# Attention with exponentials taken keys first in four query quarters, and a feed-forward stage that takes its global maxima without diagonal matrices

**Profiler page.** How to read it: one execution, slowest core, us unless ns; L and a number is a source line. 1 busy time by engine, 2 the same in 40 slices (tenths; PEclk the granted TensorE clock), 3 DMA queues, 4 the chain that set the end, 5 groups by cost and what they waited for, 6 DMA issues and landing times.

```text
span 327.8 us, 6256 instructions
## 1 busy us (share of the span) xinstructions
PE 283.1 (86%) x2454; PEld 210.3 (64%) x2461; DVE 257.1 (78%) x521; ACT 187.5 (57%) x306; POOL 128.0 (39%) x140
## 2 busy tenths in 40 slices
PE   7798888678999699549989997989999998899993
PEld 6574877667988344216668486557677775677771
DVE  3697798999798759897779889569799899865651
ACT  1258798595110358352169466297577884757650
POOL 2048899719901100000206534011566353344352
PEclk9999999999999999987999999999999999999998
DMA  6606448300001910000000000000000000010001
GB/s 211 250 2 158 92 131 211 73 2 2 4 0 35 404 76 0 0 2 0 1 0 2 0 3 0 2 0 0 3 0 0 0 3 0 0 34 1 0 0 32
DMA packets 9252, 14.21 MB, mean 43 GB/s; under 512 B 923, under 2 KB 8379, under 8 KB 8840
## 3 DMA queue, kind: packets, MB, share of 16 engines
q1 hardware_dynamic: 9224, 13.82, 13.9%
HBM read 13.21 MB, written 0.61 MB: 42 GB/s over the span
## 4 chain that ended last, share of the span: by engine, by line
DVE 32%; PE 26%; issue 15%; POOL 14%; ACT 10%; DMA 2%; POOLq 0%; SPq 0%; DVEq 0%; ACTq 0%
DVE hidl L1235 5%; POOL work L277 4%; DVE gmx L1041 3%; PE ps L608 3%; POOL hidl L1655 3%; PE ps L619 3%; PE ps L502 3%; POOL yT L1676 2%; DVE xn L823 2%; DVE work L277 2%; ACT work L1294 2%; DMA maski<-in_mask_row 2%; PE ps L632 2%; PE ps L373 2%; ACT steps L1357 1%
## 5 line engine op out<-in xcount | busy, mean ns | idle before, releaser
L1491 ACT ACTIVATE steps<-ps,p 128x512 f32<-128x512 f32 x64 | 43.9, 695 | 19.5 <-PE ps L712 14.4
L502 PE MATMUL ps<-tabs,steps 128*128 128x64 bf16 (+1 forms) x1200 | 43.9, 198 | 9.6 <-ACT steps L1357 3.8
L1235 DVE TENSOR_TENSOR hidl<-steps,hidh 128x512 fp32r<-128x512 f32 x48 | 38.7, 827 | 17.1 <-ACT hidh L1294 16.7
L502 PEld LDWEIGHTS ps<-tabs,steps 128*128 128x128 bf16 x1200 | 42.6, 98 | 11.5 <-issue 6.0
L1655 POOL TENSOR_TENSOR hidl<-steps,hidh 128x512 fp32r<-128x512 f32 x16 | 20.6, 1288 | 64.8 <-DVE hidh L1229 64.8
L1294 ACT COPY work<-ps 77x512 f32<-77x512 f32 (+1 forms) x58 | 32.1, 580 | 21.7 <-PE ps L619 9.7
L1542 POOL TENSOR_TENSOR rstd<-var,mhalf 128x4 f32<-128x4 f32 x8 | 8.1, 1014 | 74.4 <-DVE var L817 74.3
L373 PE MATMUL ps<-wsel,identb 128*128 128x512 bf16 x90 | 24.8, 412 | 6.6 <-DVE gmx L1041 6.3
L733 PE MATMUL ps<-hidh,w2h 128*128 128x512 f32 x64 | 27.0, 422 | 1.7 <-POOL hidl L1655 0.8
L1357 ACT ACTIVATE steps<-work,p 128x1024 bf16<-128x1024 int8 x24 | 27.0, 1150 | 1.3 <-DMA work<-places 1.3
L1294 ACT COPY xT<-ps 128x512 f32<-128x512 f32 (+1 forms) x11 | 6.0, 546 | 37.3 <-PE ps L367 20.1
(11 more groups left out here) (226 smaller groups left out, 627.3 us busy)
## 6 DMA issues: line engine op xcount, KB each, us to landing
work<-in_w SPq DMA_DIRECT2D x2, 2048.0 KB, 10.1
work<-places SPq DMA_DIRECT2D x8, 240.0 KB, 4.1
p<-in_pack SPq DMA_DIRECT2D x1, 1184.0 KB, 10.6
work<-places SPq DMA_DIRECT2D x4, 192.0 KB, 4.4
sel<-in_sel SPq DMA_DIRECT2D x1, 640.0 KB, 8.2
work<-places SPq DMA_DIRECT2D x4, 160.0 KB, 3.0
p<-in_pack SPq DMA_DIRECT2D x1, 602.0 KB, 5.1
work<-places SPq DMA_DIRECT2D x4, 144.0 KB, 4.0
```

The lines of the kernel that those rows point to most:

```text
L502: ins = mm(ps[:, 4 + q, (o * HO + h0) * 32:(o * HO + h1) * 32], steps[:, u % 2, t, o, q * P:q * P + P], tabs[:, b, part, at * 32:(at + h1 ...
L1235: v.tensor_tensor(hidl[:, n % 2, j, :], hid[:, j, :], hidh[:, n % 2, j, :].bitcast(F32), ALU.subtract).then_inc(hid_l, 1)
L1491: s.activation(hid[:, j, :], bank(3 + m % 4 if m % 4 < 3 else 0), ACT.Gelu, bias=f2("b1")[:, e * EJ + j:e * EJ + j + 1]).then_inc(h_sb, 1)
```

**Starting point.**

| quantity | value |
|---|---|
| time, median of 3 | 328.86 us |
| the profiled execution's own time | 329.62 us |
| its span | 327.8 us |
| TensorE busy | 283.1 us, 86% |
| VectorE busy | 257.1 us, 78% |
| ScalarE busy | 187.5 us, 57% |
| GpSimd busy | 128.0 us, 39% |
| mean granted TensorE clock | 0.986 |

**Task.**

```python
x = x + _L0_xattn_ref(...)                      # sampled cross-attention, 5 places a head
x = x + _L0_ffn_ref(_layernorm(x), ...)         # quantised feed-forward
x = x + _L1_xattn_ref(_layernorm(x), ctx, ...)  # attention over 77 keys, 16 heads of 8
x = x + _L1_ffn_ref(_layernorm(x), ...)         # 8 experts, the best 2 of them

def act_qdq(x):                                 # five of them in _L0_ffn_ref
    qmax = 2.0 ** 15 - 1.0
    scale = jnp.maximum(jnp.max(jnp.abs(x)) / qmax, 1e-12)   # over the whole tensor
    return jnp.clip(jnp.round(x / scale), -qmax - 1.0, qmax) * scale
...
x = act_qdq(x)
up = act_qdq(x @ lpbq_dequant(w_up).T)
gate = act_qdq(x @ lpbq_dequant(w_gate).T)
sig = fixed_qdq_u16(jax.nn.sigmoid(gate))
gate = act_qdq(gate * sig)
return act_qdq(gate * up) @ lpbq_dequant(w_down).T
...
scores = jnp.einsum('nhld,nhmd->nhlm', Q, K) / sqrt(8)       # _L1_xattn_ref
A = jax.nn.softmax(scores, axis=-1)
ctx = jnp.einsum('nhlm,nhmd->nhld', A, V)
return ctx.reshape(N, L, 128) @ W_fc.T
```

**Modification.**

- Quantised stage: a maximum's column is broadcast as the stationary operand against the identity, so the product with the identity is gone; factors between the scales are folded into lower bounds and later factors; ScalarE rounds gate chunks 4 and 5, which VectorE did as one pair; the last rounding goes in six chunks of 512, with ScalarE's first step on five of them.
- Attention: queries and keys are split into a high and a low part in fp32r, stacked on 96 partitions (high-high, low-high, high-low) for four heads at a time; 32 further partitions hold the row maxima and a -1 mask. Query-first scores now serve only to find the maxima. A second product, keys first, gives shifted scores already transposed, and ScalarE's exponential writes the probabilities from PSUM to where the values matmul reads them. Work goes in four quarters of 256 queries; the values of one quarter run under the next.
- ScalarE, not VectorE, copies the values; GpSimd makes both parts of the 12 weight blocks. The stacked keys are made by GpSimd in the first layer, after 12 more transfers.

```diff
 def global_max(n, b):
-    pe.wait_ge(max_diag, n + 1)
-    mm(ps[:, b, 0:P], ones, diag[:], start=True, stop=True).then_inc(max_ps, 1)
+    pe.wait_ge(max_col, n + 1)
+    mm(ps[:, b, 0:P], gm[:, n, 0:1].broadcast_to([P, P]), ident, start=True, stop=True).then_inc(max_ps, 1)
 def scale_start(n, parts):
-    link(v.tensor_reduce(gm[:, n, 0:1], parts, AX.X, ALU.max))
-    v.tensor_scalar(diag[:], ident, gm[:, n, 0:1], None, ALU.mult).then_inc(max_diag, 1)
+    v.tensor_reduce(gm[:, n, 0:1], parts, AX.X, ALU.max).then_inc(max_col, 1)
...
-for k0, k1 in ((0, 1), (1, 2), (2, 4), (4, 6)):
+for k0, k1 in ((0, 1), (1, 2), (2, 4)):
     v.tensor_scalar(chunks(GATE, k0, k1).bitcast(I32), ...)
+gate_round(5)                      # ScalarE
 sigmoid(0)
 for k in range(1, CH):
+    if k == 4:
+        gate_round(4)
     sigmoid(k)
...
-    for j0, j1 in ((0, 1), (1, FJ)):
-        r = chunk_row(RES, 0, j0, j1)
-        link(v.tensor_scalar(r, r, gm[:, 4, 4:5], ROUND, ALU.mult, ALU.add))
-        v.tensor_scalar(r, r, ROUND, gm[:, 4, 2:3], ALU.subtract, ALU.mult).then_inc(rq_dve, 1)
-    r = chunk_row(RES, 1, 0, FJ)
+    r = chunk_row(RES, 0, 0, 1)
+    link(v.tensor_scalar(r, r, gm[:, 4, 3:4], ROUND, ALU.mult, ALU.add))
+    for i in range(2 * FJ):
+        r = chunk_row(RES, i // FJ, i % FJ, i % FJ + 1)
+        if i:
+            dve.wait_ge(rt_act, i)
+        v.tensor_scalar(r, r, ROUND, gm[:, 4, 4:5], ALU.subtract, ALU.mult).then_inc(rq_dve, 1)
...
-def probs_T(u):
-    pe.wait_ge(p_exp, u + 1)
-    ...
-            ins = tr(ps[0:M, 4 + g, j * P:j * P + P], pr[:, u % 4, SCB * g + j, :], ident)
+def stack(c, i, g0=0, g1=4):
+    for g in range(g0, g1):
+        ins = mm(ps[0:ROWS, STACK_BANKS[c][g], :], pick[:, i, g, :], (q_high, q_low)[i][c][:],
+                 start=(i == 0), stop=(i == 1))
+def tops_T(r):
+    pe.wait_ge(top_split, r + 1)
+    for i in range(2):
+        ins = mm(ps[ROWS:P, 5, at:at + P], top_rows[:, i, :, :]..., ident, start=True, stop=True)
+def shifted_T(r, p):
+    if p in (0, 2):
+        pe.wait_ge(top_sb, 2 * r + p // 2 + 1)
+    if n >= 2:
+        pe.wait_ge(p_exp, n - 1)
+    for i in range(2):
+        ins = mm(ps[0:M, 4 + p % 2, i * 256:i * 256 + 256], k_stack[:, g, b, (j + i) * M:(j + i + 1) * M],
+                 q_stack[b][:, g, r % 2 * 256:r % 2 * 256 + 256], start=True, stop=True)
...
-    link(v.tensor_reduce(top, s4, AX.X, ALU.max))
-    v.tensor_tensor(pr..., s4, top..., ALU.subtract).then_inc(s_read, 1)
+    v.tensor_reduce(top..., s4, AX.X, ALU.max).then_inc(s_read, 1)
...
+for r in QUARTERS:                 # VectorE
+    split_tops(r)
+    if r + 1 < len(QUARTERS):
+        tops(4 * r + 4)
+    place_tops(r)
+    if r + 1 < len(QUARTERS):
+        for u in (5, 6, 7):
+            tops(4 * r + u)
+    if r == 3:
+        row_stats(0)
+    if r:
+        normalise(r - 1, 0)
+        normalise(r - 1, 1)
+    if r == 2:
+        add_half(0)
+    if r == 3:
+        normed(3, 0)
...
+for r in QUARTERS:                 # ScalarE
+    for p in range(PAIR):
+        exp1(r, p)                 # reads PSUM, writes the probabilities, scale=RSQ
+        if r and p == 1:
+            values_copy(r - 1, 0)
+        if r and p == 3:
+            values_copy(r - 1, 1)
+        if r == 2 and p == 6:
+            copy_context(0)
...
+for i in range(EARLY):             # GpSimd
+    g.tensor_copy(high, whole).then_inc(split_p, 1)
+    g.tensor_tensor(low, whole, high.bitcast(F32), ALU.subtract).then_inc(split_l, 1)
```

More of the change, by code:

```diff
@@ L50 @@
 HT = 2 * NT
+ROWS = 3 * SCB * HD
+QUARTERS = range(NT // 2)
+PAIR = H // 2
 SYM = (0, 1, 2)
@@ L158, in build @@
         ffn = work[:, 0:4 * FJ * T].rearrange("p (a n) -> p a n", a=4)
-        pT = work[0:M, 0:H * S].rearrange("p (h q) -> p h q", h=H)
+        probs = work[0:M, 0:H * S].rearrange("p (u h q) -> p u h q", u=2, h=H)
         w2 = work[:, 12288:16384].rearrange("p (e d) -> p e d", d=D)
@@ L168, in build @@
         w2l = split_over("w2l", [P, E * EJ, D], work_at + 4 * 12288)
-        hidh = split_over("hidh", [P, 2, EJ, 512], work_at)
-        hidl = split_over("hidl", [P, 2, EJ, 512], work_at + 4 * 4096)
+        hidh = [split_over(f"hidh{i}", [P, EJ, 512], work_at + 4 * 4096 * i) for i in range(2)]
+        hidl = [split_over(f"hidl{i}", [P, EJ, 512], work_at + 4 * (4096 * i + 2048)) for i in range(2)]
+        top_rows = split_over("top_split", [P, 2, 2, H], rows_at)
+        kx_at, k_high_at, k_low_at = coef_at, coef_at + 2496, coef_at + 3136
+        kx = nc.alloc_sbuf_tensor_at("kx", [P, H // SCB, B * M], F32, offset=kx_at)
+        k_high = split_over("k_high", [P, B * M], k_high_at)
+        k_low = split_over("k_low", [P, B * M], k_low_at)
+        pick = split_over("pick", [P, 2, H // SCB, ROWS], coef_at)
+        k_stack = split_over("k_stack", [P, H // SCB, B, SCB * M], sel_at)
+        q_stack = [split_over(f"q_stack{i}", [P, H // SCB, 512], at) for i, at in enumerate((steps_at, qT_at + 4 * T))]
+        q_high = [split_over(f"q_high{i}", [P, 512], at) for i, at in enumerate((prod_at, qT_at))]
+        q_low = [split_over(f"q_low{i}", [P, 512], at + 4 * 512) for i, at in enumerate((prod_at, qT_at))]
         xTh = split_over("xTh", [P, T], qT_at)
@@ L348, in _ @@
             fetch(2)
+            sp.wait_ge(k_split, 2)
+            heads = SCB * HD
+            for g in range(H // SCB):
+                for i, part in enumerate((k_high, k_high, k_low)):
+                    sp.dma_start(kx[heads * i:heads * i + heads, g, :],
+                                 part[heads * g:heads * g + heads, :].bitcast(F32)).then_inc(kx_in, 16)
             sp.wait_ge(cT_ps, 3)
@@ L589, in queries @@
             def queries(c):
-                rows_to_T(2, c, 6)
-                if c == 0:
-                    keep_warm(2, identb[:], warm)
                 pe.wait_ge(xT_sb, 4 + c + 1)
                 if c == 1:
[L596 to L599, removed]
+                    pe.wait_ge(q_low_done, 1)
+                mm(bank(7), f2("wq1"), xT[:, c * 512:c * 512 + 512], start=True, stop=True).then_inc(q_ps, 1)
+            def stack(c, i, g0=0, g1=4):
+                for g in range(g0, g1):
+                    if i == 0 and c == 1 and g == 0:
+                        pe.wait_ge(stack_act, 1)
+                    if i == 0 and c == 1 and g == 1:
+                        pe.wait_ge(stack_dve, 1)
+                    ins = mm(ps[0:ROWS, STACK_BANKS[c][g], :], pick[:, i, g, :], (q_high, q_low)[i][c][:],
+                             start=(i == 0), stop=(i == 1))
+                    if i == 1:
+                        ins.then_inc(stack_ps, 1)
             def scores(u):
                 t, hf = u // 2, u % 2
+                if u == 0 or u == 1:
+                    pe.wait_ge(stack_act, hf + 1)
+                    pe.wait_ge(stack_dve, hf + 1)
+                if u == HT // 2:
+                    pe.wait_ge(stack_act, 6)
                 if u >= 2:
@@ L606, in scores @@
                 for g in range(2):
-                    h = 8 * hf + SCB * g
-                    ins = mm(ps[:, 2 * hf + g, 0:SCB * M], qT[:, t * P:t * P + P],
-                             k1b[:, t // QT, h:h + SCB, :].rearrange("p h m -> p (h m)"), start=True, stop=True)
+                    ins = mm(ps[:, 2 * hf + g, 0:SCB * M], q_stack[t // QT][0:ROWS, 2 * hf + g, (t % QT) * P:(t % QT) * P + P],
+                             k_stack[0:ROWS, 2 * hf + g, t // QT, :], start=True, stop=True)
                 ins.then_inc(s_ps, 1)
-            def probs_T(u):
-                pe.wait_ge(p_exp, u + 1)
[L614 to L618, removed]
-                        ins = tr(ps[0:M, 4 + g, j * P:j * P + P], pr[:, u % 4, SCB * g + j, :], ident)
-                    ins.then_inc(pT_ps, 1)
@@ L622, in values @@
[L622 to L633, removed]
+            def tops_T(r):
+                pe.wait_ge(top_split, r + 1)
+                for i in range(2):
+                    at = (r % 2 * 2 + i) * P
+                    ins = mm(ps[ROWS:P, 5, at:at + P], top_rows[:, i, :, :].rearrange("p i h -> p (i h)").bitcast(F32), ident,
+                             start=True, stop=True)
+                ins.then_inc(top_ps, 1)
@@ new lines, in values @@
+            def values(r, g):
+                b = r // 2
+                pe.wait_ge(p_exp, PAIR * r + 2 * g + 2)
+                if r == 0 and g == 0:
+                    pe.wait_ge(v1_one, 1)
+                    pe.wait_ge(stack_act, 6)
+                if r and g % 2 == 0:
+                    pe.wait_ge(c1_row, 2 * (r - 1) + g // 2 + 1)
+                if r == 2 and g == 0:
+                    pe.wait_ge(c1T_sb, 1)
+                if r == 2 and g == 2:
+                    pe.wait_ge(xres1, 1)
+                for j in range(4):
+                    h = 4 * g + j
+                    ins = mm(ps[32 * j:32 * j + 32, 6 + g // 2, g % 2 * 256:g % 2 * 256 + 256], v1[:, b, 32 * h:32 * h + 32],
```

(168 more changed lines are left out.)

169 lines of the change are left out of this document (85 added, 84 removed).

**Outcome.** Slower: a run takes 2.1% more time than it did.

The kernel after takes 338.56 us (median of 4 runs, 334.56 to 344.4), the one before 328.8 us beside it. The ratio is 1.0209, with a 95% interval of 1.0142 to 1.0277: slower by 2.1%. The ratios in this document leave out runs that lie over 1.5% above the fastest of their kernel, here the 344.4 us; the medians as they stand are 3.0% apart. Forecast were 315.5 us and a range of 309 to 321.5. The profiled execution took 337.99 us, its span is 336.2 us, its mean granted TensorE clock 0.947 (before: 0.986). 25 runs of the kernel before, taken beside the experiments, lie between 328.3 and 332.89 us; the four of after spread further, and their order nearly follows the mean clock: 334.56 us at 0.960, 337.99 at 0.947, 339.12 at 0.951, 344.4 at 0.915.

The account below looks back on a forecast made before the run. The prediction took ScalarE, at 25.1 us, to pace the attention loop instead of TensorE. Gains of 8.5 (attention), 2.8 (quantised stage) and 2 (experts' start) summed to 13.3 us, so 315.5 us, range 309 to 321.5.

Parts of the forecast that it names:

- the attention 8.5 us shorter: Attention: exponentials end near 203.5 us, first Gelu at 206 us where before it sat at 214.7, so 8.5 us gained.
- its granted clock drops to half in the quarters: Attention quarters: TensorE works less densely, about 20 us of matmuls take 20 us more, giving 335 us; slower, chance 0.03.
- The pace passes to ScalarE: Attention loop: ScalarE sets the pace instead of TensorE; exponentials 19.8 us plus copies 5.3 us make 25.1 us.
- the three waits of ScalarE between the quarters: Attention's quarter boundaries: placing of maxima waits behind normalising, at the third behind the residual add; about 4.5 us added.
- The serial start: Attention's front: from transposed rows at 160 us, through splits, stack and maxima, to the first exponential at about 174 us.
- From the last exponential to the first Gelu: Attention's end: exponentials end near 203.5 us and the first Gelu comes 2.5 us later, at 206 us.
- The stacked keys fit in GpSimd's idle 8 us: First layer: making the stacked keys fits in GpSimd's idle 8 us; no time was added to the sum.
- The quantised stage: Chain of scales: five identity products at 0.29 us, the 0.75 us gate pair and about 0.6 us of rounding go; 2.8 us.
- The experts' start: VectorE is freed of four value copies and two normalisations, about 3.7 us of work, 2 us counted on the path.

**Why the prediction was wrong.**

The forecast was 13.3 us of gain, to 315.5 us; the kernel became slower, 338.56 us against 328.8 (ratio 1.0209, interval 1.0142 to 1.0277).

Two causes in the attention do most of it, and a later start of all that follows the first layer (4.8 us) does the rest. The forecast had the attention 8.5 us shorter, and it became 6.7 us longer. Of these 15.2 us, 4.1 went away when the clock was held at full speed by idle matmuls; by the kernels' ratios that is 1.4 of the 2.1% of slowdown. The other 11.1 stayed: at full clock the new attention took 58.6 us against 55.9 before, so it gains nothing there either.

**What made the kernel clearly slower is TensorE's clock in the new attention.** With cheaper score products (305 ns each instead of 423), no transposes, and ScalarE and VectorE between its steps, TensorE stood idle for 2.2 of the 5 us before 177 us, and the granted clock then fell from 2.4 to 1.2 GHz (0.51 on average from 177 to 197 us). Before the change it was busy 15.99 of 16 us from 168 to 184 us, at full clock. With idle matmuls alone put into those waits, the clock stayed at 1.00, the attention took 58.6 us instead of 62.7 though TensorE had more to do, and the kernel took 332.31 us, ratio 1.0066 instead of 1.0209: 1.4 of the 2.1%. The Trainium skill, "TensorE: Matmul & The Clock Gate", section "What's actually happening", describes a gate that passes a share of the clock's pulses by how busy TensorE has been recently; by that rule, the trace agrees: 0.50 after the waits, 1.00 with the waits filled.

I had this way as the strongest to a slower kernel, "its granted clock drops to half in the quarters", with 335 us, and gave slower a chance of 0.03. The mechanism was named and its chance put too low; its price of 20 us was too high, as the fall lasted for two quarters of four and holding the clock took 4.3 us off them. That 335 us lies near the measured time is luck: it has 20 us of clock on a sum that lacked the rest. Nothing in the trace of the kernel before spoke for a full clock in a thinner loop, and that trace already showed it fall once, after a stretch in the quantised stage where TensorE was busy 3.38 of 8 us (0.52 on average from 144 to 151 us).

**"The pace passes to ScalarE", 25.1 us: wrong.** This is the step that cost most of the missing gain. ScalarE's exponentials take 18.4 us (I had 19.8), so their price was nearly right, but it waits for TensorE 22.5 us between them, and still 18.2 us with the clock held. The third quarter, at full clock, shows what binds. The chain of waits in the kernel after (start us, us, what), from its keys-first products to those of the fourth quarter:

```profile
200.95 0.70 PE ps L664 x4
201.65 0.57 PE ps L683 x8
202.22 0.40 PE ps L664 x2
202.62 0.28 PE ps L640 x2
202.90 0.57 PE ps L683 x8
203.47 0.40 PE ps L664 x2
...
205.01 0.66 PE ps L692 x4
...
206.67 0.30 DVE xn L1225
...
207.02 0.67 PE ps L699 x4
207.71 0.59 ACT xT L1388
...
208.35 1.17 PE ps L706 x8
209.54 0.70 DVE xr L1230
210.27 0.19 DVE top_split L1210
...
210.73 0.64 PE ps L649 x4
211.39 0.44 DVE q_stack L1217
...
211.88 0.70 PE ps L664 x4
```

Up to 206 us it runs through TensorE's own list in its fixed order: keys-first products (L664), values (L683), scores (L640), row transposes (L692). Behind that it goes from engine to engine, each waiting for the one before: VectorE normalises (L1225), TensorE transposes (L699), ScalarE copies, TensorE projects (L706), VectorE adds the residual (L1230) and splits the maxima, TensorE transposes them (L649), VectorE places them (L1217). That quarter takes 10.9 us from exponential to exponential (201.45 to 212.38), of which ScalarE is busy 5.9 and TensorE 8.7. My sum gave a quarter 6.3 us of ScalarE and 1.5 of waiting at its end. It left out TensorE's own list, which in that quarter holds seven kinds of matmul, and made the second chain too short: the three waits of ScalarE between the quarters came to 9.8 us (11.0 with the clock held), where I had 4.5. With the maxima split, transposed and placed a quarter earlier, the quarter took 9.6 us, so that order is worth 1.3 of the 10.9; how the rest divides between TensorE's list and the chain is read from the trace and was not tested. With the clock held, first exponential to first Gelu takes 41.8 us; I had 32.

**The serial start.** I had the first exponential 14.1 us after the chunk's rows reach TensorE; it came after 15.8 us (162.30 to 178.09). The kernel before needed 7.3 us. One us of the miss is VectorE's first split of the maxima, which took 1.22 us beside a GpSimd product and 0.17 to 0.19 in the later quarters. From the last exponential to the first Gelu I had 2.5 us; it took 5.5 us, with a value copy, the gates' exponential and a 1.28 us table load that the kernel before paid too and I left out. (My own figures for the end, 214.7 before and 206 after, differ by 8.7 us; the sum used 8.5.)

**"The stacked keys fit in GpSimd's idle 8 us": wrong.** I judged the idle stretch by GpSimd's work alone. The keys must first go through twelve transfers that queue behind 24 others. SyncE's queue and GpSimd in the kernel after:

```profile
43.20 16.31 SPq L358 DMA_DIRECT2D work<-places  x24
...
67.43 1.73 SPq L369 DMA_DIRECT2D kx<-k_low  x1
```

```profile
70.48 5.24 POOL L1763 TENSOR_TENSOR k_stack<-kx,p 128x616 fp32r<-128x616 f32 x4 [10.28 <-issue]
```

GpSimd idled 10.28 us and stacked the keys when it should have begun the weighting, its products of fetched rows and attention weights in the first layer. The weighting began at 77.9 us instead of 72.4, and the first residual add came 4.8 us late (2.3 in another execution with the same first layer). Moving the stacking behind the weighting gave 6.5 us back there, and the quantised stage took 5.1 us of it again, since VectorE's normalisation then waited for it (4.76 us instead of 1.11) and TensorE, idle meanwhile, had a lower clock behind it (0.78 and 0.88 in the two stretches of 5 us from 109.6).

**The quantised stage: right in its main.** 2.8 us were forecast; 2.4 show in every trace in which GpSimd's stacking does not run into the stage, and the kernel before with this part of the change alone took 328.72 us against 330.16 (ratio 0.9942).

**The experts' start: mis-sized.** 2 us forecast, 0.7 measured in the profiled pair, where its first matmuls ran partly at half clock (0.66 on average from 221 to 226 us). Another execution with the same experts' stage took 0.9 us less than the kernel before, and four took 0.9 to 1.1 us more, with a fall of the clock near 300 us; a gain clear of the clock is not shown.

Summed on the profiled pair, forecast against measured: first layer 0 and +4.8, quantised stage -2.8 and -2.4, attention -8.5 and +6.7, experts -2 and -0.7. The attention's 15.2 us of error is about 2 at its start, 3 before the first Gelu, 4 of the clock (net of the added matmuls), and some 6 for the quarters' length at full clock.

**What to carry to other kernels.**

When a change thins an engine's work, price the new loop by every engine's list of work in its fixed order, the thinned one's too, and treat TensorE's full clock as something the dense old loop had paid for: look in the old trace for stretches as thin as the new ones will be, and read the clock behind them. An idle stretch of an engine is only usable by work whose inputs are there when it begins, and GpSimd's products are not free for VectorE even when GpSimd has the time for them. Measure parts of a large change alone: here one part was worth 0.6% and was buried under the rest.

**What the runs showed of the hardware.**

- Some VectorE instructions that meet a GpSimd product wait for it. Under the stacking products (1.2 to 1.5 us each) VectorE's products of 320 elements took 1.39 us instead of 0.49, four normalisations 4.76 us instead of 1.11, and a cast of 32 columns beside GpSimd's weight products 1.22 us instead of 0.18. Not all do: the maxima read from PSUM took 0.80 us at 178.25 us, inside a GpSimd product that ran from 178.09 to 179.35, as they do elsewhere. Two rows of the kernel after show it end to end, GpSimd's product from 174.30 to 175.57 and VectorE's cast from 174.39 to 175.61:

```profile
174.30 1.27 POOL L1790 TENSOR_TENSOR w1l<-work,w1h 128x512 fp32r<-128x512 f32 x1
174.39 1.22 DVE L1210 CAST top_split<-top 128x32 fp32r<-128x32 f32 x1
```

The Trainium skill, "SBUF — State Buffer", section "SBUF: two separate sides", says that VectorE and GpSimd share one pair of ports under an exclusive lock, held for a whole instruction; the trace agrees, 1.39 against 0.49 us.

- One program scattered with its granted clock: the kernel with the stacking of keys moved behind the weighting took 331.56 us at a mean clock of 0.972, 336.41 us at 0.955 and 340.33 us at 0.938. Profiles of such kernels are compared by stage, with the clock of the stage beside it.
- Transfers of 19.2 KB each cost SyncE's queue 0.6 to 1.7 us to issue here; twelve of them took from 59.56 to 69.16 us.
